# Non-local attention through a Gram matrix on eight cores: ScalarE and VectorE programs, weight loads and early Gram passes in another order

**Trace summary.** How to read it: one execution, slowest core, us unless ns; L and a number is a source line. 1 busy time by engine, 2 the same in 40 slices (tenths; PEclk the granted TensorE clock), 3 DMA queues, 4 the chain that set the end, 5 groups by cost and what they waited for, 6 DMA issues and landing times.

```text
span 64.8 us, 1035 instructions; the slowest of 8 cores (61.0 to 64.8 us)
## 1 busy us (share of the span) xinstructions
PE 55.1 (85%) x304; PEld 49.4 (76%) x304; DVE 36.5 (56%) x76; ACT 30.3 (47%) x57; POOL 1.7 (3%) x8
## 2 busy tenths in 40 slices
PE   1998969999996599791299999999999999999910
PEld 1978959999976485690399989988888888888900
DVE  1008044980899378905989498752326084566640
ACT  1835055925768658339543185138855594000000
POOL 3100000000000310000000000000000000000000
PEclk9999999999999999999975799999999999999996
DMA  0494999989899899720000000000000004455553
GB/s 0 129 215 24 225 319 340 321 301 196 231 242 205 219 252 387 297 89 3 0 0 0 0 0 10 0 0 0 0 0 0 0 0 162 162 192 224 221 214 120
DMA packets 4468, 8.58 MB, mean 132 GB/s; under 512 B 624, under 2 KB 1008, under 8 KB 4464
## 3 DMA queue, kind: packets, MB, share of 16 engines
q1 hardware_dynamic: 4464, 8.53, 46.2%
HBM read 6.43 MB, written 2.10 MB: 132 GB/s over the span
## 4 chain that ended last, share of the span: by engine, by line
PE 46%; DMA 25%; SPq 16%; issue 4%; DVE 2%; ACT 1%; ACTq 0%; DVEq 0%
PE bank L498 42%; DMA gT<-g_wT_dram 25%; SPq L185 7%; SPq L189 5%; PE bank L597 4%; SPq L181 2%; SPq L196 1%; ACT X_high L236 1%; DVE ZT L405 1%; DVE phi_sum_parts L360 1%; SPq L191 1%; DVE S_low L327 1%; ACT S_high L245 0%; PE bank L579 0%; ACT gT_high L231 0%
## 5 line engine op out<-in xcount | busy, mean ns | idle before, releaser
L505 PE MATMUL bank<-Z_high 128*128 128x390 f32 (+1 forms) x32 | 10.0, 329 | 0.9 <-DVE Z_low L327 0.6
L505 PE MATMUL bank<-Z_low,Z_high 128*128 128x390 f32 (+1 forms) x32 | 9.9, 311 | 0.0
L505 PE MATMUL bank<-Z_high,Z_low 128*128 128x390 f32 (+1 forms) x32 | 9.9, 311 | 0.0
L327 DVE TENSOR_TENSOR Z_low<-ZT,Z_high 128x512 fp32r<-128x512 f32 x8 | 5.5, 692 | 7.2 <-ACT Z_high L226 7.2
L405 DVE SCALAR_TENSOR_TENSOR ZT<-bank,scale,X 128x512 f32<-128x512 f32 (+1 forms) x9 | 6.2, 691 | 3.9 <-PE bank L498 3.9
L498 PE MATMUL bank<-phiT_high,S_high 128*128 128x256 f32 x16 | 5.5, 343 | 2.7 <-DVE S_low L327 2.7
L505 PEld LDWEIGHTS bank<-Z_high 128*128 128x128 f32 x32 | 6.2, 199 | 1.4 <-issue 1.4
L226 ACT CAST Z_high<-ZT 128x512 fp32r<-128x512 f32 x8 | 4.8, 621 | 4.8 <-DMA ZT<-ctxT_dram 4.7
L498 PE MATMUL bank<-theta_low,L_high 128*128 128x512 f32 (+1 forms) x18 | 6.6, 365 | 0.0
L498 PE MATMUL bank<-theta_high,L_low 128*128 128x512 f32 (+1 forms) x18 | 6.6, 365 | 0.0
L498 PE MATMUL bank<-theta_high,L_high 128*128 128x512 f32 (+1 forms) x18 | 6.6, 365 | 0.0
(11 more groups left out here) (81 smaller groups left out, 98.4 us busy)
## 6 DMA issues: line engine op xcount, KB each, us to landing
ZT<-ctxT_dram SPq DMA_DIRECT2D x8, 256.0 KB, 6.9
X<-x_dram SPq DMA_DIRECT2D x8, 256.0 KB, 13.3
out_dram<-ZT SPq DMA_DIRECT2D x7, 256.0 KB, 2.1
phiT<-phi_wT_dram SPq DMA_DIRECT2D x1, 512.0 KB, 9.9
thetaT<-theta_wT_dram SPq DMA_DIRECT2D x1, 512.0 KB, 10.5
gT<-g_wT_dram SPq DMA_DIRECT2D x1, 512.0 KB, 16.1
wT<-w_wT_dram SPq DMA_DIRECT2D x1, 512.0 KB, 15.5
out_dram<-ZT SPq DMA_DIRECT2D x2, 128.0 KB, 2.0
```

The lines of the kernel that those rows point to most:

```text
L327: return nc.vector.tensor_tensor(dst, whole, high.bitcast(f32), ALU.subtract)
L505: mm = nc.tensor.matmul(s_bank(i), Zp[s][:, n, i, 0:P], Zp[m][:, n, S_BLOCKS[i], :], start=(n == 0 and q == 0), stop=(n == NB - 1 and q == ...
```

**Timings so far.**

| | before |
|---|---|
| time, median of 3 runs | 65.89 us (65.14 to 66.0) |
| span of the profiled execution, slowest core | 64.8 us (cores: 61.0 to 64.8) |
| PE (TensorE) busy | 55.1 us, 85% of the span, 304 matmuls |
| DVE (VectorE) busy | 36.5 us, 56% |
| ACT (ScalarE) busy | 30.3 us, 47% |
| chain that ended last | PE 46%, DMA 25%, SPq (issue of loads) 16%, issue 4%, DVE 2%, ACT 1% |
| HBM read, written | 6.43 MB, 2.10 MB |

**Task.**

```python
g_x = _conv1x1(g_w, g_b, x_2).transpose(0, 2, 1)
theta_x = _conv1x1(theta_w, theta_b, x).transpose(0, 2, 1)
phi_x = _conv1x1(phi_w, phi_b, x_2)
W = jnp.einsum('bnc,bcm->bnm', theta_x, phi_x) / phi_x.shape[-1]
y = jnp.einsum('bnm,bmc->bnc', W, g_x).transpose(0, 2, 1)
wy = _conv1x1(w_w, w_b, y)
inv_std = jax.lax.rsqrt(bn_var + EPS)
wy = bn_gamma[None, :, None] * (wy - bn_mean[None, :, None]) * inv_std[None, :, None] + bn_beta[None, :, None]
return wy + x
```

**Modification.** The ScalarE and VectorE programs are written in another order, with some sequences put into helpers (the chain of batch-norm scales is `scales(1)` to `scales(10)`). The keeping of S for the mirrors and its rounding become separate steps, and so do the reading of the sums of Z and the splitting of S. The theta weights are loaded first, then half of x, then the phi weights. In Gram steps 1 to 3 TensorE does the high-high passes as soon as Z is rounded, the others when it is split.

```diff
--- before.py
+++ after.py
@@ -138,8 +138,8 @@
         HIGH, LOW = 0, 1
         PASSES = ((HIGH, HIGH), (HIGH, LOW), (LOW, HIGH))
 
-        PHI_W, THETA_W, G_W, W_W = range(4)
-        WEIGHTS = [(phiT, phiTp, phi_loaded), (thetaT, thetaTp, theta_w_loaded),
+        THETA_W, PHI_W, G_W, W_W = range(4)
+        WEIGHTS = [(thetaT, thetaTp, theta_w_loaded), (phiT, phiTp, phi_loaded),
                    (gT, gTp, g_loaded), (wT, wTp, w_loaded)]
 
         def z_blocks(n):
@@ -189,10 +189,10 @@
                 sp.dma_start(ZT[:, n, :], ctxT[n * P:(n + 1) * P, :]).then_inc(z_loaded[n], 16)
                 if n == 0:
                     sp.dma_start(cols[:, :], columns).then_inc(params_loaded, 16)
-            load_weights(PHI_W, phi_wT)
             load_weights(THETA_W, theta_wT)
             for n in range(CB):
                 load_x(n)
+            load_weights(PHI_W, phi_wT)
             sp.dma_start(phi_b_row[:, :], phi_b_row_in.to_broadcast([P, CI])).then_inc(rows_loaded, 16)
             for n in range(CB, CB * NH):
                 load_x(n)
@@ -235,10 +235,17 @@
                 act.wait_ge(x_loaded[j][n // CB], 16)
                 nc.scalar.copy(Xp[HIGH][:, j, part], X[:, j, part]).then_inc(x_rounded, 1)
 
+            def root_variance():
+                act.wait_ge(var_ready, 1)
+                nc.scalar.activation(newton[:, 1, :], newton[:, 0, :], ACT.Sqrt).then_inc(rooted, 1)
+
             def round_s(i):
                 act.wait_ge(s_filled, i + 1)
+                nc.scalar.copy(s_row(Sp[HIGH], i), s_bank(i)[:, :, 0:P]).then_inc(s_rounded, 1)
+
+            def keep_s(i):
+                act.wait_ge(s_filled, i + 1)
                 nc.scalar.copy(S_full[:, OF_ROW[i], :], s_bank(i)[:, AT_IN_ROW[i], 0:P]).then_inc(s_kept, 1)
-                nc.scalar.copy(s_row(Sp[HIGH], i), s_bank(i)[:, :, 0:P]).then_inc(s_rounded, 1)
 
             def round_mirror(g):
                 act.wait_ge(mirror_filled, g + 1)
@@ -255,6 +262,14 @@
                 i = T_ORDER[n]
                 nc.scalar.copy(Tp[HIGH][:, i, :], T_full[:, i, :]).then_inc(t_rounded, 1)
 
+            def round_phi_sum():
+                act.wait_ge(parts_step, CB)
+                nc.scalar.copy(phi_sum_p[HIGH][:, :], phi_sum_parts[:, :]).then_inc(phi_parts_rounded, 1)
+
+            def read_phi_sum():
+                act.wait_ge(phi_sum_filled, 1)
+                nc.scalar.copy(phi_sum_row[:, :], bank[PHI_SUM_BANK][:, 0:CI]).then_inc(phi_sum_read, 1)
+
             def round_m(m):
                 act.wait_ge(m_whole, m + 1)
                 nc.scalar.copy(Mp[HIGH][:, m, :], M_full[:, m, :]).then_inc(m_rounded, 1)
@@ -266,6 +281,8 @@
             def shift_x(n):
                 j, part = x_part(n)
                 act.wait_ge(x_split, n + 1)
+                if n == 0:
+                    act.wait_ge(scales_made, 2)
                 nc.scalar.activation(X[:, j, part], X[:, j, part], ACT.Identity,
                                      bias=shift[:, j:j + 1]).then_inc(x_shifted, 1)
 
@@ -273,53 +290,53 @@
             act.wait_ge(ones_made, 1)
             nc.scalar.activation(table[:, :], ones[:, 0:1], ACT.Sqrt)
             nc.scalar.copy(ones_r[:, :], ones[:, :]).then_inc(ones_rounded, 1)
-            for n in range(2):
+            round_z(0)
+            round_z(1)
+            root_variance()
+            for n in range(2, 8):
                 round_z(n)
-            act.wait_ge(var_ready, 1)
-            nc.scalar.activation(newton[:, 1, :], newton[:, 0, :], ACT.Sqrt).then_inc(rooted, 1)
-            for n in range(2, NB):
-                round_z(n)
+            round_weights(THETA_W)
+            round_s(0)
+            keep_s(0)
+            round_x(0)
+            keep_s(1)
+            round_s(1)
+            for n in range(1, 4):
+                round_x(n)
+            round_mirror(0)
+            round_s(2)
+            round_mirror(1)
+            keep_s(2)
+            keep_s(3)
             round_weights(PHI_W)
-            round_weights(THETA_W)
-            round_x(0)
-            round_x(1)
-            round_s(0)
-            round_x(2)
-            round_x(3)
-            round_s(1)
-            round_x(4)
-            round_s(2)
-            round_mirror(0)
-            round_x(5)
             round_s(3)
-            round_mirror(1)
+            round_mirror(2)
+            for n in range(4, 7):
+                round_x(n)
+            round_t(0)
+            round_x(7)
+            round_t(1)
             round_weights(G_W)
-            round_x(6)
-            round_mirror(2)
             round_theta(0)
-            round_x(7)
-            round_t(0)
-            act.wait_ge(parts_step, CB)
-            nc.scalar.copy(phi_sum_p[HIGH][:, :], phi_sum_parts[:, :]).then_inc(phi_parts_rounded, 1)
-            for n in range(1, CB):
-                round_t(n)
+            round_phi_sum()
+            round_t(2)
             round_weights(W_W)
+            round_t(3)
+            shift_x(0)
+            read_phi_sum()
+            shift_x(1)
             round_theta(1)
-            act.wait_ge(phi_sum_filled, 1)
-            nc.scalar.copy(phi_sum_row[:, :], bank[PHI_SUM_BANK][:, 0:CI]).then_inc(phi_sum_read, 1)
-            for m in range(IB):
-                round_m(m)
-            act.wait_ge(scales_made, 2)
-            shift_x(0)
-            shift_x(1)
-            round_theta(2)
-            shift_x(2)
+            round_m(0)
+            for n in range(2, 5):
+                shift_x(n)
+            round_m(1)
             round_l(0)
             round_l(1)
-            shift_x(3)
+            shift_x(5)
+            round_theta(2)
+            shift_x(6)
             round_theta(3)
-            for n in range(CB, 2 * CB):
-                shift_x(n)
+            shift_x(7)
 
         @block.vector
         def _(dve):
@@ -342,8 +359,13 @@
 
             def split_s(i):
                 dve.wait_ge(s_rounded, i + 1)
+                dve.wait_ge(s_kept, i + 1)
+                low(s_row(Sp[LOW], i), s_bank(i)[:, :, 0:P], s_row(Sp[HIGH], i)).then_inc(s_split, 1)
+
+            def read_zsum(i):
+                dve.wait_ge(s_rounded, i + 1)
+                dve.wait_ge(s_kept, i + 1)
                 nc.vector.tensor_copy(zsum[:, i:i + 1], s_bank(i)[:, 0, P:P + 1]).then_inc(zsum_read, 1)
-                low(s_row(Sp[LOW], i), s_bank(i)[:, :, 0:P], s_row(Sp[HIGH], i)).then_inc(s_split, 1)
 
             def split_mirror(g):
                 dve.wait_ge(mirror_rounded, g + 1)
@@ -406,85 +428,115 @@
                                                scalar=scale[:, j:j + 1], in1=X[:, j, start:start + size],
                                                op0=ALU.mult, op1=ALU.add).then_inc(out_ready, 1)
 
+            v, root, r = (newton[:, n, :] for n in range(3))
+
+            def scales(step):
+                if step == 1:
+                    dve.wait_ge(params_loaded, 16)
+                    nc.vector.tensor_scalar(v, cols[:, VAR:VAR + CB], EPS, None, ALU.add).then_inc(var_ready, 1)
+                elif step == 2:
+                    nc.vector.tensor_tensor(shift[:, :], cols[:, W_B:W_B + CB], cols[:, MEAN:MEAN + CB],
+                                            ALU.subtract).then_inc(chained, 1)
...
+            def split_phi_sum():
+                dve.wait_ge(phi_parts_rounded, 1)
+                low(phi_sum_p[LOW][:, :], phi_sum_parts[:, :], phi_sum_p[HIGH][:, :]).then_inc(phi_parts_split, 1)
+
             for t, value in zip(Zp, (1.0, 0.0)):
                 nc.vector.memset(t[:, :, :, P:BW].bitcast(f32), value).then_inc(ones_columns_made, 1)
+
+
+            scales(1)
             split_z(0)
-
-
-            v, root, r = (newton[:, n, :] for n in range(3))
-            dve.wait_ge(params_loaded, 16)
-            nc.vector.tensor_scalar(v, cols[:, VAR:VAR + CB], EPS, None, ALU.add).then_inc(var_ready, 1)
-            nc.vector.tensor_tensor(shift[:, :], cols[:, W_B:W_B + CB], cols[:, MEAN:MEAN + CB],
-                                    ALU.subtract).then_inc(chained, 1)
             split_z(1)
+            scales(2)
             split_z(2)
-            dve.wait_ge(rooted, 1)
-            nc.vector.reciprocal(r, root).then_inc(chained, 1)
+            scales(3)
+            scales(4)
             split_z(3)
-            dve.wait_ge(chained, 2)
-            nc.vector.tensor_tensor(root, r, r, ALU.mult).then_inc(chained, 1)
             split_z(4)
-            dve.wait_ge(chained, 3)
-            nc.vector.tensor_tensor(root, root, v, ALU.mult).then_inc(chained, 1)
+            scales(5)
             split_z(5)
-            dve.wait_ge(chained, 4)
-            nc.vector.tensor_scalar(root, root, -0.5, 1.5, ALU.mult, ALU.add).then_inc(chained, 1)
+            scales(6)
             split_z(6)
-            dve.wait_ge(chained, 5)
-            nc.vector.tensor_tensor(r, r, root, ALU.mult).then_inc(chained, 1)
             split_z(7)
-            dve.wait_ge(chained, 6)
```

(118 more changed lines are left out.)

**Predicted.** The prediction took TensorE, busy 85% of the span, to set the end, its operand stops being the price to win. Savings of 6.1 + 0.3 less 1.7 us gave 4.7, so 65.9 - 4.7 is 61.2 us, range 59.6 to 63.4.

**After the run.** Run time went down by 5.8%.

The changed kernel is faster: its time against the kernel before is 0.942, 95% interval 0.932 to 0.952. It took 61.4 and 61.6 us; the five executions of the kernel before took 65.1 to 66.0 us, and the ratio corresponds to 65.3 us for it. In three other executions of the changed kernel the granted clock of two to four cores of one die was about 0.85 and the time 65.4 to 66.0 us, and slow executions stay out of the times compared here.

A forecast was written before the change was run, and what follows sets the result against it.

The forecast's parts named there:

- The fall of the clock: Eight microseconds after TensorE's long stop for the low half of S: granted clock 0.63, then 0.94; removing this saves 1.7 us.
- the stop term: TensorE's two stops for the low half of S, the long one from mirror 2 queueing behind g weights: 2.7 us saved.
- The kept copies: TensorE's three stops for the kept copies of S before its mirror transposes: 1.7 us saved.
- What is given back: Around theta 0 and the T blocks: last X block about 1.1 us late, phi weights some 0.6 more; 1.7 us lost.
- No new wait behind T: Behind T: g weights, X 5 to 7 and w weights come just in time, so no new wait was found.
- Loads and early Gram passes: Loads move the same bytes, theta weights and X earlier; high-high passes first in Gram steps 1 to 3 save 0.3 us.

**Why the prediction was right.**

The prediction was 61.2 us, faster, because TensorE's stops for the kept copies and for mirror 2, and the fall of its clock, would go. They did, and the kernel went from about 65.3 us to 61.5 us. Two terms of the sum were mis-sized, and their errors had opposite signs.

**The main cause: mirror 2 no longer queues behind the load of the g weights.** ScalarE runs its program in order, and in the kernel before its rounding of the g weights stood ahead of that of mirror 2. The g weights were rounded at 28.66 us, when they landed; mirror 2, complete in its bank at about 26.5 us, was rounded at 30.13 and split by VectorE at 31.34, there too behind the g weights. TensorE stopped 2.44 us for it on the slowest core (1.6 to 2.8 us by core). Its transposes and the end of the stop, in the kernel before:

```profile
26.08 0.41 PE L513 MATMUL bank<-ident,ZT 128*128 128x128 f32 x2 [0.22 <-ACT ZT L240]
...
31.91 0.36 PE L498 MATMUL bank<-phiT_high,S_high 128*128 128x256 f32 x1 [2.44 <-DVE S_low L327]
```

Two runs show the cause from both sides. With only mirror 2 put ahead of the g weights in the kernel before, on ScalarE and on VectorE, it took 63.1 instead of 65.3 us, and the stretch from theta 0 to the row of phi sums 12.4 instead of 15.1 us, as in the changed kernel (12.5). With only ScalarE's rounding of mirror 2 put back behind the g weights in the changed kernel, it took 65.2 and 65.8 us, no gain left. The Trainium skill, page "PSUM — Partial Sum Buffer", section "Engine vs sequencer instructions", says that the queues of ScalarE, VectorE and GpSimd are strictly first in, first out; by that rule, an operand that is ready waits with the one that is not, and this trace agrees, with 2.17 us of ScalarE waiting for the g weights ahead of a mirror that was complete.

**The fall of the clock: cause right, price right on one core and too high for the time.** The prediction added 1.7 us because the granted clock was 0.63 and 0.94 in the eight microseconds behind the stop on the slowest core. It did fall because TensorE had been idle: with the same stop filled by matmuls of ones the clock stayed 1.00 on all eight traced cores, and so it did with the stop taken away. On the slowest core the size held too: its stretch fell from 16.6 to 12.5 us, 4.1 us, which is the stop term of 2.7 and the clock term of 1.7 us less the new stop of 0.3 us for X. But in the trace before the clock fell on three cores only, those whose stop was 2.4 us or more. Of the kernel before, two more cores, and one microsecond of the slowest:

```profile
28.00:32.00 4.00, 2.20 (x19) 2.02 (x18) 2.62 (x5) 2.94 (x5) 0.00 (x0) 1.00 0.07 27
32.00:36.00 4.00, 4.00 (x31) 3.78 (x30) 3.53 (x10) 1.62 (x4) 0.00 (x0) 1.00 0.00 0
...
28.00:32.00 4.00, 1.17 (x8) 1.00 (x8) 2.56 (x5) 2.93 (x5) 0.00 (x0) 0.93 0.06 25
32.00:36.00 4.00, 4.00 (x25) 4.00 (x25) 3.23 (x8) 1.50 (x4) 0.00 (x0) 0.65 0.00 0
...
34.00:35.00 1.00, 1.00 (x7) 1.00 (x7) 1.00 (x3) 0.41 (x1) 0.00 (x0) 0.50 0.00 0
```

The first two lines are core 1 (longest stop 1.8 us, clock 1.00), the next two core 4 (2.8 us, 0.65). The last one is core 7, the slowest: 0.50 is the lower of the clock's two levels, 1.2 and 2.4 GHz. Core 1 had a span of 63.9 us all the same, since its Gram matrix ended late. The metric is the slowest core, so taking the fall away alone can lower it only from 64.8 to 63.9 us, which is 0.9 us and not 1.7: behind the core on which the term was read stand cores that never had it. The Trainium skill, page "TensorE: Matmul & The Clock Gate", section "What's actually happening", says that throttled is the default state of this clock and that activity releases it. The traces agree: from 32 to 36 us 1.00 with the stop filled, and 0.63 to 0.70 on the three cores of the kernel before that stopped longest.

**The kept copies: right.** The prediction gave 1.7 us for TensorE's stops ahead of the mirror transposes. They were 0.3 to 1.8 us by core, 1.2 us in the mean, and are gone. Putting S rows and mirrors ahead of X in the kernel before, with its own loads, removed them too, so ScalarE's order is what made them. Theta 0 began at 21.2 us there, and at 22.6 us in the kernel before; but it began at 22.0 and 22.1 us in the two other kernels with the old order of S rows and X (mirror 2 first alone, and the stop filled), so of the 1.5 us by which it begins earlier in the changed kernel (21.0 us) about 1 us is the order's, and the rest differs from execution to execution.

**What is given back: mis-sized.** The prediction took off 1.7 us: 1.1 us in which theta 0 waits for its last X block and 0.6 us for the phi weights. Measured were 0.3 us and 0 to 0.3 us. The stop for X is 0.3 us on every core, whether theta 0 began at 20.2 or at 21.8 us: in VectorE's program the last X block stands behind the S rows, which come at a fixed distance from the end of the Gram matrix, as theta 0 does. On the slowest core its split was done 2.5 us after theta 0 began, and TensorE needed 2.3 us for the three blocks ahead of it (21.79 to 24.11 us, with the stop to 24.41). The prediction had set the start of theta 0 and the arrival of that block by separate estimates, and the difference of the two was 0.8 us too large. This error and that of the clock have opposite signs, and the sum of 4.7 us came out as near the measured 3.8 us as it did for that reason also. The forecast of the time is closer than that of the gain by luck: 4.7 us was taken off 65.9 us, the median of three executions; off 65.3 us it gives 60.6 us.

**No new wait behind T: right, and it was not free.** After the phi-sum row the changed kernel takes 25.7 us against 25.9. The kernel before with only S rows and mirrors moved ahead of X and of the g weights does not do this: it had stops of up to 1.6 us for the phi sums and took 63.1 us, no less than with mirror 2 first alone. On its cores without a fall of the clock the part behind the phi sums took 26.4 us. The changed kernel also computes the phi sums ahead of splitting the g weights, and splits X blocks 5 to 7 behind the T rows. That this is what takes the 0.7 us away is likely and was not tried alone; it leaves about half of the 1.6 us between 63.1 and 61.5 us unexplained.

**Loads and early Gram passes: small.** With the old load order the changed kernel took 61.3 to 61.7 us, no loss that can be seen, though waits for X grew from 0.3 to as much as 1.6 us on a core. With the old Gram passes it took 61.8 to 62.1 us; waits for the halves of Z grew by 0.5 us a core. The prediction had 0.3 us for the early passes; the intervals of the two times overlap, so neither bears that out nor refutes it.

**What to carry to other kernels.**

Where engines run in order, look at every wait of a helper engine for a load and ask what stands behind it that is ready and on the path: here moving one rounding of 0.36 us, and the split that goes with it, ahead of those of the weights still being loaded was worth 2.2 us. Then follow the operands that the critical engine reaches next, since each stop removed lets it arrive earlier at the following one; here new stops of up to 1.6 us came up behind the T blocks when only S rows and mirrors were moved. And read a term of the sum on all cores before adding it, when the slowest one sets the time.

**What the runs showed of the hardware.**

The granted clock fell behind short stops of TensorE, and not by their length alone. In the changed kernel with mirror 2 put back it fell behind stops of 1.9 to 2.7 us and not behind 0.6 to 1.6 us; in the kernel before it fell at 2.4 to 2.8 us and not at 1.8 us or less. But in the kernel before with S rows and mirrors moved ahead it fell on a core that had stops of only 1.1 and 0.6 us within 3 us (34.00 and 36.10 us), and not on one with 1.2 and 0.5 us at nearly the same times.

Each fall cost the same. On all eleven cores that show one, the granted clock was 0.50 at its lowest, and the clock lost (1 less the granted clock, summed over windows of one microsecond) came to 1.7 us, whether the stop had been 1.9 or 2.8 us. It did not always fall during the stop: on one core of the kernel before the matmuls resumed at 30.03 us and the clock fell at about 31. A stop near this size thus costs its own length on some cores and 1.7 us more on others: the stretch from theta 0 to the phi sums varied from 13.3 to 17.4 us between cores of one execution, and by 0.2 us where there was no such stop.
